# A two-layer attention and feed-forward kernel: five key projections moved behind the first stage, key rotation moved into the attention

### What is the reference?

```python
x = x + fake_quant(layernorm(x)) @ fake_quant(ctx)            # 256x512 @ 512x512, per batch
x = x + mx_linear(silu(mx_linear(h, w_gate)) * mx_linear(h, w_up), w_down)   # h = layernorm(x)
#       mx_linear(x, w) = mx_quant(x, 3) @ mx_quant(w, 1).T, blocks of 32, inner width 1376
q = rope(layernorm(x) @ wq)     # 32 heads of 128
k = rope(ctx @ wk)              # 8 heads of 128; rope: k * cos + rotate_half(k) * sin
v = ctx @ wv                    # 8 heads of 128
x = x + concat(softmax(q @ k.T / sqrt(128) + mask) @ v) @ wo  # 4 query heads share a key head
x = x + (silu(h @ gate_w.T * s) * (h @ up_w.T * s)) @ down_w.T * s           # h = layernorm(x)
```

### Which lines change?

Eleven of the sixteen key projections stay in the first stage, and its order of units is written out in a table (STEPS): it begins with one key unit and four value units of the first half of the width. The other five (LATE_KEYS) are issued between the parts of the first feed-forward block, before the last row tile is turned, and in the ramp of the attention. Only the two units of key head 0 are rotated in the first stage; the others are stored as projected. In the attention, the next head's keys are loaded as they are and with halves swapped, GpSimd multiplies one by the cosine and the other by the sine, and VectorE adds them. The identity's cast moves from VectorE to ScalarE, the loads at the start are reordered, VectorE's chunk work is split into peaks and exponents with the clip behind the layer norm and the row quantisation, and the last two row tiles of the attention's output use different banks, with their row statistics taken earlier. GpSimd waits for the last layer norm before it splits the second slice of the second feed-forward weights. Buffers are laid out anew to fit.

```diff
+
+STEPS = (
+    ([("v", 0, 0), ("v", 1, 0), ("v", 2, 0), ("v", 3, 0)], [("k", 0, 1)]),
+    ([("v", 0, 1), ("v", 1, 1)], [("k", 1, 0)]),
+    ([("k", 1, 1), ("v", 2, 1)], [("k", 2, 0)]),
+    ([("v", 3, 1), ("k", 2, 1)], [("v", 4, 0)]),
+    ([("v", 4, 1), ("k", 3, 0)], [("k", 3, 1)]),
+    ([("v", 5, 0), ("v", 5, 1)], [("k", 4, 0)]),
+    ([("k", 4, 1), ("v", 6, 0)], [("v", 6, 1)]),
+    ([("v", 7, 0), ("v", 7, 1)], [("k", 5, 0)]),
+)
+LATE_KEYS = ((5, 1), (6, 0), (6, 1), (7, 0), (7, 1))
+LATE_BANK = (3, 6, 2, 1, 3)
+VALUES = [unit[1:] for step in STEPS for part in step for unit in part if unit[0] == "v"]
+KEYS_AT = {1: 2, 3: 3, 4: 4, 5: 5}
+Q_AT, L0_AT = 1, 4
...
 
             return bank(7 if isinstance(head, int) and head == 1 else 6)
 
+        def project_bank(V, i):
+
+            return bank(6 if isinstance(V, int) and V == NUNIT - 1 and i == 1 else 7)
+
...
             return ROTATE[place[unit] % len(ROTATE)]
 
+        def keys_out(i, b):
+
+            n = 2 * i + b
+            return (k_roped, n + 1) if i == 0 else (k_copied, n - 1)
...
             mx_load(0)
             sp.dma_start(X[:], x.rearrange("(t p) d -> p t d", p=P)).then_inc(x_in, 16)
             sp.dma_start(sc[:], scalars).then_inc(sc_in, 16)
+            wv_load(0)
+            sp.dma_start(idf[:], ident).then_inc(id_in, 16)
+            mx_load(1)
             sp.dma_start(ropeK[:], rope_k).then_inc(rk_in, 16)
-            sp.dma_start(ctxT[:, :, CTX:2 * CTX], ctx_cols[:, CTX:2 * CTX].rearrange("(k p) c -> p k c", p=P)).then_inc(ctxT_in[1], 16)
-            mx_load(1)
-            for n in range(2):
-                sp.dma_start(wv_sb[:, :, n * 512:(n + 1) * 512],
-                             wv[:, n * 512:(n + 1) * 512].rearrange("(k p) c -> p k c", p=P)).then_inc(wv_in[n], 16)
-            sp.dma_start(idf[:], ident).then_inc(id_in, 16)
+            ctxT_load(1)
+            mx_load(2)
+            wv_load(1)
             k_load(1)
+            key_store(0, 0)
+            stores(STEPS[0][0])
             sp.dma_start(ctx_f[:], ctx_rows.rearrange("(t p) d -> p t d", p=P)).then_inc(ctx_in, 16)
-            mx_load(2)
-            for i in range(NFULL):
-                if i + 2 < NFULL:
-                    k_load(i + 2)
+            mx_load(NRAW)
+            stores(STEPS[0][1])
+            for i in range(1, NFULL):
+                if i in KEYS_AT:
+                    k_load(KEYS_AT[i])
                 if i + NRAW <= NFULL:
                     mx_load(i + NRAW)
...
-                    sp.dma_start(kr[:, b], k_scr[bass.ds(g, 1), b].rearrange("o p c -> (o p) c")).then_inc(kr_in[b], 16)
+                    rows = k_scr[bass.ds(g, 1), b].rearrange("o p c -> (o p) c")
+                    sp.dma_start(kr[:, b], rows).then_inc(kr_in[b], 16)
+                    if not first_keys(g):
+                        sp.dma_start(kr_swp[0:64, b], rows[64:128]).then_inc(kr_in[b], 16)
+                        sp.dma_start(kr_swp[64:128, b], rows[0:64]).then_inc(kr_in[b], 16)
 
             def values_load(g, b):
...
+                key_store(i, b)
+            sp.wait_ge(ffn0_done, NT)
             for U in range(4):
                 unit(U, U, 0)
+                if U == 0:
+                    key_store(*LATE_KEYS[4])
+            for slot in range(NSLOT):
+                sp.wait_ge(k_stored[slot], 16 * 2 * NKV // NSLOT)
             with sp.Fori(1, NKV - 1) as g:
                 for u in range(4):
...
                     pe.wait_ge(wv_in[h], 16)
-                n = take(("v", i, h))
+                if i == 4:
+                    pe.wait_ge(ctxT_in[1], 16)
                 for k in range(KD):
                     last = mm(bank(n), ctxT[:, k, i * P:(i + 1) * P], wv_sb[:, k, h * 512:(h + 1) * 512], start=(k == 0), stop=(k == KD - 1))
                 last.then_inc(v_sums, 1)
 
-
+            def project_context(units):
+                for kind, i, j in units:
+                    n = take((kind, i, j))
+                    if kind == "k":
+                        keys(i, j, n)
+                    else:
+                        values(i, j, n)
+
+            keys(0, 0, 0)
             for i in range(NFULL):
-                keys(i, 0)
-                keys(i, 1)
-                if i == 0:
+                project_context(STEPS[i][0])
+                if i == 1:
                     pe.wait_ge(consts_ready, 2)
-                else:
+                    pe.wait_ge(k_roped, 1)
+                if i > 0:
                     mx_turn(i - 1, 0)
-                values(i, 0)
+                project_context(STEPS[i][1])
                 if i > 0:
                     mx_turn(i - 1, 1)
-                values(i, 1)
-                if i == 1:
+                if i == Q_AT:
                     pe.wait_ge(q1_ready, NT)
                     turn_quantised(0)
                 if i == L0_AT - 1:
...
                     last = nc.tensor.transpose(bank16(0, IPAD)[:, c * P:(c + 1) * P], int_q[:, t % 2, c * P:(c + 1) * P], idb[:])
                 last.then_inc(intq_turned, 1)
 
+            def late_keys(n, parts):
+
+                i, b = LATE_KEYS[n]
+                if parts[0] == 0:
+                    pe.wait_ge(wk_in[i % 2], 16 * (i // 2 + 1))
+                    if n == 1:
+                        pe.wait_ge(inter_ready, 3 * NT)
+                    if n == 2:
+                        pe.wait_ge(ffn0_done, 3)
+                    if n == 3:
+                        pe.wait_ge(intT_ready, NT)
+                    if n == 4:
+                        pe.wait_ge(ffn0_done, 4)
+                key_part(i, b, LATE_BANK[n], parts)
+
             def down(t):
                 pe.wait_ge(intT_ready, t + 1)
+                if t == 1:
+                    pe.wait_ge(*keys_out(*LATE_KEYS[0]))
                 after(pe, ffn0_done, t - 1)
                 for c in range(NI):
                     last = mm(bank(2 + t % 2), int_T[:, t % 2, c * P:(c + 1) * P], WT[:, 2 * NI + c], start=(c == 0), stop=(c == NI - 1))
                 last.then_inc(down_sums, 1)
 
             gate_up(0)
+            late_keys(0, range(0, 2))
             mx_turn(NFULL - 1, 0)
             mx_turn(NFULL - 1, 1)
             gate_up(1)
             mx_turn(NFULL, 0)
+            late_keys(0, range(2, 4))
             pe.wait_ge(mx_kept, 2 * NFULL + 1)
             turn_inter(0)
             for t in range(2, NT):
                 gate_up(t)
                 down(t - 2)
                 turn_inter(t - 1)
+            late_keys(1, range(0, 2))
             down(NT - 2)
+            late_keys(1, range(2, 4))
             turn_inter(NT - 1)
+            late_keys(2, range(0, 2))
             down(NT - 1)
+            late_keys(2, range(2, 4))
 
             def turn_rows(turn, banks):
 
                 for t in range(NT):
+                    if turn == 2 and t == NT - 1:
+                        late_keys(3, range(KD))
                     pe.wait_ge(ln_ready, 4 * turn + t + 1)
                     for k in range(KD):
...
+                    pe.wait_ge(*keys_out(*LATE_KEYS[3]))
                 cols = slice(b * SEQ + (j % 2) * P, b * SEQ + (j % 2) * P + P)
...
                              [wo_sb[:, pair, hh, s] for s in range(2)], hh == 0, hh == 1)
                 if hh == 1:
                     last.then_inc(proj_sums, 1)
...
                     if j % 2 == 0:
                         project(U, u, j)
...
+
+                if (i, b) in LATE_KEYS:
+                    return LATE_BANK[LATE_KEYS.index((i, b))]
+                return rotating(("k", i, b))
+
+            def copy_keys(i, b):
                 act.wait_ge(k_sums, 2 * i + b + 1)
-                after(act, k_roped, 2 * (i - 1) + b + 1)
-                n = rotating(("k", i, b))
+                slot = (2 * i + b) % NSLOT
+                after(act, k_stored[slot], 16 * (i // 2))
+                copy(k_st[:, slot], bank(key_bank(i, b))).then_inc(k_copied, 1)
+
+            def swap(b):
+                act.wait_ge(k_sums, b + 1)
+                n = 0 if b == 0 else rotating(("k", 0, b))
                 copy(k_swp[0:64, b], ps[64:128, n * 512:(n + 1) * 512])
                 copy(k_swp[64:128, b], ps[0:64, n * 512:(n + 1) * 512]).then_inc(k_swapped, 1)
 
             def copy_values(i, h):
...
             mx_lift(0, 1)
+            act.wait_ge(id_in, 16)
+            copy(idb[:], idf[:]).then_inc(consts_ready, 1)
+            copy_values(0, 0)
             rows_scale()
-            for i in range(NFULL):
-                swap(i, 0)
+            copy_values(1, 0)
+            copy_values(2, 0)
+            mx_lift(1, 0)
+            copy_values(3, 0)
+            mx_lift(1, 1)
+            rows_keep()
+            swap(1)
+            for i in range(1, NFULL):
+                copy_unit(STEPS[i][0][0])
                 mx_lift(i + 1, 0)
-                swap(i, 1)
-                if i == 0:
-                    rows_keep()
-                if i >= 1:
...
                 if i + 1 < NFULL:
```

(155 more changed lines are left out.)

108 lines of the change are left out of this document (66 added, 42 removed).

### What did one profiled run look like?

How to read it: one execution, slowest core, us unless ns; L and a number is a source line. 1 busy time by engine, 2 the same in 40 slices (tenths; PEclk the granted TensorE clock), 3 DMA queues, 4 the chain that set the end, 5 groups by cost and what they waited for, 6 DMA issues and landing times.

```text
span 748.4 us, 10869 instructions
## 1 busy us (share of the span) xinstructions
PE 686.8 (92%) x3099; PEld 502.1 (67%) x3104; DVE 544.9 (73%) x1054; ACT 373.4 (50%) x697; POOL 431.5 (58%) x387
## 2 busy tenths in 40 slices
PE   4698997997758999999999999999999999499998
PEld 1244443443336788888888888888888888388886
DVE  4877789957876788888788887888887895721113
ACT  1567533354234765666666566666665663111111
POOL 2465753741326776676766667676767453546672
PEclk9699998999989999999999999999999999799999
DMA  9943432122202121302122212112030112203221
GB/s 341 373 137 123 153 127 70 57 70 78 78 28 86 57 71 44 99 28 88 52 63 63 70 42 61 65 42 98 28 98 28 30 27 86 85 18 109 84 84 56
DMA packets 37162, 63.58 MB, mean 85 GB/s; under 512 B 3216, under 2 KB 11536, under 8 KB 36112
## 3 DMA queue, kind: packets, MB, share of 16 engines
q1 hardware_dynamic: 37136, 63.26, 25.7%
HBM read 53.81 MB, written 9.44 MB: 85 GB/s over the span
## 4 chain that ended last, share of the span: by engine, by line
PE 79%; DVE 9%; issue 4%; POOL 3%; ACT 2%; DMA 2%; SPq 1%; DVEq 0%; POOLq 0%; ACTq 0%
PE ps L539 16%; PE ps L541 16%; PE ps L540 16%; PE ps L601 11%; PE ps L568 7%; PE ps L447 5%; PE ps L455 5%; DMA idf<-in_ident 2%; PE ps L495 1%; DVE f L1138 1%; DVE f_amax L1133 1%; POOL k_swp L915 1%; DVE mx_amax L1095 1%; DVE f6c L1145 1%; POOL wq_sb L937 1%
## 5 line engine op out<-in xcount | busy, mean ns | idle before, releaser
L946 POOL TENSOR_SCALAR prob<-prob,rinv 128x512 f32<-128x512 f32 x128 | 89.0, 696 | 122.3 <-DVE rinv L1259 122.3
L810 ACT ACTIVATE prob<-ps,nmax 128x512 f32<-128x512 f32 x128 | 88.3, 690 | 61.8 <-DVE nmax L1252 59.5
L821 ACT CAST pT<-ps 128x512 fp32r<-128x512 f32 x128 | 75.1, 587 | 82.5 <-PE ps L568 81.6
L601 PE MATMUL ps<-xt,wq_sb 128*128 128x512 f32 x384 | 106.5, 403 | 5.2 <-POOL wq_sb L937 2.2
L1252 DVE CUSTOM_DVE_ANT_0 ps<-ps,mask_sb 128x512 f32<-128x512 f32 x128 | 88.3, 690 | 18.5 <-PE ps L541 17.5
L1273 DVE TENSOR_TENSOR pT<-ps,pT 128x512 fp32r<-128x512 f32 x128 | 86.8, 678 | 4.7 <-ACT pT L821 1.7
L601 PEld LDWEIGHTS ps<-xt,wq_sb 128*128 128x128 f32 x384 | 73.9, 194 | 24.0 <-issue 4.4
L568 PE MATMUL ps<-idf,prob 128*128 128x128 f32 x512 | 76.6, 272 | 0.0
L447 PE MATMUL ps<-ctxT,wk_sb 128*128 128x512 f32 x128 | 64.0, 657 | 12.0 <-DMA ctxT<-in_ctx_cols 9.9
L568 PEld LDWEIGHTS ps<-idf,prob 128*128 128x128 f32 x512 | 63.9, 141 | 16.2 <-POOL prob L946 0.3
L455 PE MATMUL ps<-wv_sb,ctxT 128*128 128x512 f32 x128 | 65.4, 658 | 7.2 <-DVE idb L1152 3.6
(11 more groups left out here) (148 smaller groups left out, 1614.8 us busy)
## 6 DMA issues: line engine op xcount, KB each, us to landing
mx_raw<-in_mxw SPq DMA_DIRECT2D x8, 1024.0 KB, 7.4
wq_raw<-in_wq SPq DMA_DIRECT2D x32, 256.0 KB, 3.2
wo_raw<-in_wo SPq DMA_DIRECT2D x32, 256.0 KB, 2.7
k_scr<-k_cos SPq DMA_DIRECT2D x16, 256.0 KB, 3.1
v_scr<-v_st SPq DMA_DIRECT2D x16, 256.0 KB, 2.7
kr<-k_scr SPq DMA_DIRECT2D x16, 256.0 KB, 2.8
vr<-v_scr SPq DMA_DIRECT2D x16, 256.0 KB, 3.9
ffn_raw<-in_gate_w SPq DMA_DIRECT2D x11, 256.0 KB, 2.7
```

The costliest lines, as they stand in the source:

```text
L601: last = mm(query_bank(H), wq_sb[:, par, l, k], xt[:, r, k], start=(n == 0), stop=(n == 11))
L810: nc.scalar.activation(prob[:, j], bank(j % 2), ACT.Exp, bias=nmax[:, j:j + 1], scale=-1.0, accum_out=rsum[:, j:j + 1]).then_inc(exps, 1)
L821: copy(pT[:, v % 2, 0, :, i * P:(i + 1) * P], bank(2 + i % 2).rearrange("p (k c) -> p k c", k=4)).then_inc(ph_ready, 1)
L946: nc.gpsimd.tensor_scalar(prob[:, i], prob[:, i], rinv[:, i:i + 1], 1.0, ALU.mult, ALU.mult).then_inc(probs, 1)
```

### How long did it take before?

| | before |
|---|---|
| median of 3 runs | 748.83 us (747.35 to 748.9) |
| profiled execution | 750.52 us, span 748.4 us |
| TensorE busy in the span | 686.8 us (92%) |
| VectorE busy | 544.9 us (73%) |
| ScalarE busy | 373.4 us (50%) |
| GpSimd busy | 431.5 us (58%) |
| data moved | 63.58 MB, mean 85 GB/s |

### Did it help?

The edit saved 4.9% of the run time.

| | before | after |
|---|---|---|
| median | 748.12 us (4 runs, 747.35 to 748.9) | 711.68 us (4 runs, 709.34 to 713.25) |
| ratio | | 0.951, 95% interval 0.948 to 0.9541 |
| span of the profiled execution | 748.4 us | 710.0 us |
| TensorE busy | 686.8 us | 672.4 us (95%) |
| VectorE busy | 544.9 us | 525.8 us |

The change takes 36.4 us off the median. The median before is that of four executions here, and was 748.83 us of three when the prediction was made.

The account below looks back on a forecast made before the run. TensorE was taken to bound the kernel, through the attention and, between stalls, the first stage. First stage -29, returning projections +6, attention +1, end -2 sum to -24, so 748.8 becomes about 725 us, range 714 to 737.

Parts of the forecast that it names:

- the 24 forecast: Whole kernel: net saving in us, from -29 + 6 + 1 - 2 = -24, taking 748.8 to about 725 us.
- First stage: about -29 us: First stage: five key projections leaving (17.2 us), 8 us of start waits and about 4 us of a stall saved.
- the whole 17.2 us of five projections: First stage: five of sixteen key projections leave; two take 6.87 us back to back, so five take 17.2 us.
- 8 us of waits at the start: First stage: 8 saved of 13.5 us that TensorE waits, 9.9 for context columns and 3.6 for the identity's cast.
- 4 us of a stall behind the kept weights: First stage: ScalarE's copies free banks, so about 4 us of VectorE's 7.0 us go; the stall is 5.0 us.
- 6 us to show: Feed-forward stage and attention's ramp: of the 17.2 us of returning projections two thirds are hidden, 6 us show.
- The 1 us charged for the rotation in the attention: Attention: GpSimd's added multiplications, about 36 us in all, still fit beside its 67.44 us busy of 100; 1 us charged.
- The end's 1 to 2 us: Attention's end: earlier row statistics and the second bank give 1 to 2 us.
- The danger named, 761 us: Steady attention loop: GpSimd's bursts delay normalised rows, all 36 us surface in TensorE, about 761 us; slower given 0.05.

### Why was the prediction wrong?

The direction was right, and 711.68 us lies 2.3 us below the range. Each term was mis-sized. Between the two traces the first stage gave 5.9 us more than forecast, the projections that come back 7.3 us more, the attention 1.7 us less, the end 1.0 us more, and the last block, which had no term, 1.8 us: with the rounding, 14.4 us more than the 24 forecast (38.4 between the traces, 36.4 between the medians).

**The main cause.** TensorE bounds the kernel, and the change fills or removes time in which it stood idle or ran below full clock in the first 240 us. 34.94 of the 38.4 us between the two traces are gained before the first feed-forward block (it begins at 132.07 us, not 167.01). Two runs show two large parts. Leaving the rotation of keys out of the kernel before, orders kept, made it 10.9 us faster (749.36 to 738.49 us), with the first stage 12.2 us shorter. Putting the five projections back into the first stage of the changed kernel made it 15.6 us slower (727.29 against 711.68 us), with the first stage 10.9 us longer. The remaining 11.9 us of the first stage belong to all the rest of the change there (the order of loads and of units, the identity's cast, VectorE's split chunk work); these were not run apart, and neither was what the rotation gives once the order is new, so this split goes by one path through the changes.

**"First stage: about -29 us" was too small by 6 us, and the step that failed is counting each wait at its own length, with the work between the waits at full clock.** The term was put together from the whole 17.2 us of five projections, 8 us of waits at the start and 4 us of a stall behind the kept weights. These are the first stages whole: length, TensorE busy, weight loads, VectorE, ScalarE, GpSimd, granted clock, share and rate of the DMA engines. In this order: before the change; before without rotation; after the change with the five projections put back; after the change.

```profile
0.00:167.01 167.01, 140.30 (x422) 63.69 (x425) 132.25 (x179) 80.69 (x101) 86.38 (x40) 0.92 0.47 163
0.00:154.80 154.80, 134.41 (x425) 61.65 (x425) 118.25 (x147) 70.39 (x85) 66.20 (x24) 0.94 0.52 175
0.00:142.94 142.94, 128.77 (x425) 60.22 (x425) 104.90 (x150) 72.23 (x88) 66.87 (x26) 0.99 0.55 190
0.00:132.07 132.07, 114.54 (x383) 53.26 (x385) 106.39 (x150) 69.29 (x83) 65.93 (x26) 0.96 0.57 194
```

The first three do the same work on TensorE. From the first to the third the stage gets 24.1 us shorter: idle time falls by 12.5 us (26.7 to 14.2), which is what the prediction's 8 + 4 us stood for, and the same instructions are busy for 11.5 us less, for which it had nothing. Leaving out the rotation alone gives half of either, 6.3 us of idle time and 5.9 us of busy time. TensorE's first four units (a unit is one projection of a tile, eight f32 instructions) before the change took 6.38, 6.66, 6.65 and 5.37 us where a unit in a gapless run takes 3.5, so they alone lost 11 us on top of the waits ahead of them; the granted clock from 20 to 50 us was 0.79 of full speed, and 0.89 after the change, where the first four value units ran in 14.00 us. The Trainium skill, page "TensorE: Matmul & The Clock Gate", section "What's actually happening", states that "the default state is throttled, and activity releases the throttle"; the traces agree, with units of the same shape at 6.66 us behind a wait and 3.5 us in a gapless run.

From the third row to the fourth five projections, 17.2 us of work, leave the stage, and it gets only 10.9 us shorter. TensorE is idle for 3.4 us more, since it catches up with VectorE and waits 2.8 us for a bank, and its busy time falls by 14.2 us, not by 17.2.

**That idle time came out near 12 us was in part luck.** The waits for the context columns and the cast, 13.5 us, were to lose 8. With all sixteen projections still in the stage the context columns were waited for 6.7 us and the value weights, a new wait, 1.5 us: 5.3 us less. The waits for the kept weights, 5.8 us in this stage, went altogether, where 4 us were counted; but they were put down to VectorE owing key rotations, and without any rotation 4.6 of the 5.8 us stayed. And 5.7 us of waits for banks that the rotation and a copy of values held (3.6 and 2.1 us), which had no term, went too, against 4.3 us of new and longer ones elsewhere.

**The identity's cast was credited as a wait to be saved.** Loading it early and moving the wait to its first use, on top of the kernel before without rotation, gave 1.65 us where 4.0 us were waited for. TensorE was 6.3 us ahead at the second of the eight steps, and 1.15 us ahead at the end of the stage, since it then waited for ScalarE's copies and for the chunks. Loading the first value weights later in the changed kernel showed the same from the other side: 6.4 us more of waiting for them cost 3.2 us. So in these two runs a wait at the start of this stage was worth about half of its length or less by itself.

**"6 us to show" for the projections that come back: none shows, and this is the largest miss.** The 17.2 us of work now stand in the first feed-forward block and in the ramp, the attention's first units in which its pipeline fills. The rows from the block's start to the first turned probabilities, before the change, after it, and after it with the five projections put back into the first stage:

```profile
167.01:239.81 72.80, 52.76 (x274) 31.73 (x277) 52.89 (x104) 27.07 (x41) 24.59 (x18) 0.93 0.20 66
132.07:203.54 71.47, 65.26 (x314) 36.56 (x317) 52.91 (x104) 29.94 (x46) 25.25 (x19) 1.00 0.26 90
142.94:216.14 73.20, 54.71 (x276) 32.38 (x277) 53.00 (x104) 27.06 (x41) 24.55 (x18) 0.91 0.20 69
```

VectorE is busy for 53 us in all three. Against the third row the five projections fill 12.3 us of idle time (18.5 to 6.2), and TensorE's busy time grows by only 10.6 us for 17.2 us of work, since all of it then runs at a granted clock of 1.00, not 0.91. With three quarters of the late work left out the kernel took 714.16 us, not less, and there 24 query instructions took 7.30 us, not 5.69 (granted clock 0.83, not 1.00).

**The 1 us charged for the rotation in the attention was right in kind and too small.** GpSimd's 28 more multiplications (four on each of seven key heads) of 1.29 us would be 36 us if they surfaced in full. Between the first and the last turned tile the kernel takes 2.68 us more, and 2.65 of them go when the rotation and its loads are left out (391.07 to 388.42 us). They are paid almost wholly in the second to fourth of the attention's 32 units; from the fifth to the 28th a unit takes 12.77 us before, after and without rotation, and between 300 and 500 us GpSimd still waited 34.5 us for VectorE's reciprocals.

**The end's 1 to 2 us was short.** From the last turned probabilities to the turning of the last rows the kernel takes 17.55 us, not 20.55. The change has earlier row statistics and a second bank there; which of the two gives the 3.0 us was not run. All five kernels with the new end show 17.6 us, and all three with the old one 20.6.

**The danger named, 761 us if GpSimd's bursts of multiplications held up the rows in the steady loop, did not come.** GpSimd rose from 67.44 to 80.73 us busy in 100, and TensorE stayed at 100.00.

### What carries over to other kernels?

Before summing waits on a bounding TensorE, compare the same unit of matmuls behind a wait and in a gapless run: what the lower clock adds can be nearly as large as the waits (11.5 beside 12.5 us here), and work that is moved into a gap can pay for itself by it. The saving of a removed wait is bounded by the next chain: look how far ahead of the second engine TensorE may get before a buffer stops it. Work added to an engine that is off the path should be priced apart for the steady loop, where it was free here, and for the ramp, where it was not.

### What did the runs show that was not expected?

The last block, from the last layer norm's turned rows to the end, takes 97.8 us in two traces (after the change, and with the value weights later) and 99.7 to 100.1 us in the six others, although its code is the same in all five kernels built on the change. The turning of the rows took 3.31 and 3.53 us in the first two and 3.65 us in the others, and the granted clock over the whole block was 0.99 and 0.98 in the first two and 0.95 or 0.96 in the others. So up to 2 us of a single comparison here, the 1.8 us of the last block above among them, are clock in this block and need not be the edit.

Some of GpSimd's own operations became slower beside the new work. The multiplication of the swapped queries, over 300 to 500 us, after the change and then without rotation in the attention (durations in ns, smallest, median, largest):

```profile
L1086 POOL TENSOR_TENSOR q_swp<-q_swp,ropeQ x15: 1288/1720/1742, 308.1 to 488.9; 128x512 f32<-128x512 f32 x15
```

```profile
L1083 POOL TENSOR_TENSOR q_swp<-q_swp,ropeQ x16: 1290/1297/1312, 306.1 to 498.0; 128x512 f32<-128x512 f32 x16
```

The median misleads: eight of the fifteen take 1.72 to 1.74 us and seven 1.29 to 1.31. Each of the eight began while VectorE was in an instruction with two SBUF inputs, four times the new addition of the rotated halves and four times the subtraction of the value's parts, which the kernel before has too; none of the seven did. Two of the eight:

```profile
423.14 0.87 DVE L1456 TENSOR_TENSOR vt<-vr,vt 128x512 fp32r<-128x512 f32 x1
423.44 1.72 POOL L1086 TENSOR_TENSOR q_swp<-q_swp,ropeQ 128x512 f32<-128x512 f32 x1
...
436.28 1.11 DVE L1452 TENSOR_TENSOR kr<-kr,kr_swp 128x512 f32<-128x512 f32 x1 [0.19 <-POOL kr_swp L1098]
436.81 1.74 POOL L1086 TENSOR_TENSOR q_swp<-q_swp,ropeQ 128x512 f32<-128x512 f32 x1
```

Before the change GpSimd began first, and VectorE's subtraction was the longer one, 1.22 us where it takes 0.68 us when it begins at the end of the multiplication:

```profile
405.45 1.30 POOL L949 TENSOR_TENSOR q_swp<-q_swp,ropeQ 128x512 f32<-128x512 f32 x1
406.08 1.22 DVE L1290 TENSOR_TENSOR vt<-vr,vt 128x512 fp32r<-128x512 f32 x1
```

The Trainium skill, page "GPSIMD Engine Reference", section "1. Specifications", says that GpSimd shares its SBUF interfaces with VectorE and contends with VectorE instructions that have two SBUF inputs. The traces agree: of the two instructions, the one that began second took 0.4 to 0.5 us longer.
